# The order of TensorE's work in two attentions, planned step by step by the readers' clocks

**Profile.** One profiled execution on the slowest core, in us unless ns is written; L12 is line 12 of the kernel. 1 busy time (PEld: TensorE's weight loads), 2 busy tenths in 40 slices (PEclk: granted clock), 3 DMA queues, 4 the chain that ended last, 5 costly groups with the idle time before them and its releaser, 6 DMA issues.

```text
span 432.7 us, 6595 instructions; the slowest of 8 cores (424.3 to 432.7 us)
## 1 busy us (share of the span) xinstructions
PE 348.8 (81%) x2661; PEld 200.5 (46%) x2661; DVE 252.4 (58%) x431; ACT 163.5 (38%) x218; POOL 78.3 (18%) x150
## 2 busy tenths in 40 slices
PE   0699859978687988887989999993976798879934
PEld 0355535544333342343767775582443444444623
DVE  1755696779777666315325733344359767872363
ACT  1153405653556556475111123200420446557022
POOL 4648140211010103223121200001000000000074
PEclk9999977999899898899999999997895699998968
DMA  7142000000000601000857410000020000000001
GB/s 185 49 112 80 1 4 2 16 17 14 2 17 3 183 3 50 18 14 16 269 89 245 126 36 2 0 2 0 0 50 0 2 3 2 3 3 2 2 1 48
DMA packets 14908, 18.07 MB, mean 42 GB/s; under 512 B 4269, under 2 KB 10221, under 8 KB 14878
## 3 DMA queue, kind: packets, MB, share of 16 engines
q1 hardware_dynamic: 13214, 15.48, 12.8%
q0 software_dynamic: 1664, 2.17, 2.1%
HBM read 15.22 MB, written 0.66 MB: 37 GB/s over the span
## 4 chain that ended last, share of the span: by engine, by line
PE 59%; DVE 25%; DMA 4%; issue 4%; ACT 4%; POOL 3%; SPq 1%; POOLq 0%; DVEq 0%
DVE tops L1066 19%; PE psum L1022 12%; PE psum L1425 7%; PE psum L825 7%; PE psum L965 5%; PE psum L1009 5%; PE psum L842 4%; PE psum L988 4%; PE psum L1443 4%; PE psum L870 3%; ACT prob L1043 3%; PE psum L1228 2%; DMA x<-in_x 2%; POOL rstd L446 1%; PE psum L811 1%
## 5 line engine op out<-in xcount | busy, mean ns | idle before, releaser
L1066 DVE TENSOR_REDUCE tops<-psum 128x2 f32<-128x1024 f32 (+3 forms) x120 | 132.7, 1148 | 42.0 <-PE psum L988 41.7
L1043 ACT ACTIVATE prob<-psum 128x1024 f32<-128x1024 f32 (+3 forms) x128 | 111.4, 895 | 114.9 <-PE psum L1009 113.6
L1009 PE MATMUL psum<-qT,kT 64*128 64x512 f32 (+7 forms) x320 | 59.3, 405 | 8.2 <-DVE tops L1066 5.4
L988 PE MATMUL psum<-kT,qT 64*128 64x512 f32 (+3 forms) x288 | 61.0, 451 | 5.3 <-DVE tops L1066 3.6
L1022 PE MATMUL psum<-prob,val 128*32 128x512 f32 (+7 forms) x640 | 60.8, 502 | 0.0
L965 PE MATMUL psum<-earlier_queries,eyes 64*128 64x128 bf16 (+2 forms) x384 | 28.4, 227 | 15.9 <-DVE tops L1066 9.9
L445 POOL TENSOR_SCALAR shifted<-moments 128x1 f32<-128x1 f32 (+2 forms) x23 | 5.5, 241 | 191.3 <-DVE moments L432 190.7
L988 PEld LDWEIGHTS psum<-kT,qT 64*128 64x128 f32 x288 | 29.2, 209 | 21.1 <-issue 8.9
L1009 PEld LDWEIGHTS psum<-qT,kT 64*128 64x128 f32 x320 | 29.3, 196 | 15.6 <-DVE tops L1066 8.7
L1100 POOL DMA_DIRECT2D norm<-heads x32 | 15.9, 502 | 110.0 <-ACT heads L1052 110.0
L965 PE MATMUL psum<-later_keys,eyes 64*128 64x256 bf16 (+2 forms) x288 | 29.7, 288 | 7.1 <-DVE tops L1066 3.6
(11 more groups left out here) (115 smaller groups left out, 415.1 us busy)
## 6 DMA issues: line engine op xcount, KB each, us to landing
prob<-in_w_in SPq DMA_DIRECT2D x14, 256.0 KB, 3.4
prob<-in_w_down SPq DMA_DIRECT2D x14, 128.0 KB, 4.0
w_qkv<-in_w_qkv SPq DMA_DIRECT2D x2, 768.0 KB, 8.2
w_qkv<-in_w_in SPq DMA_DIRECT2D x6, 256.0 KB, 4.5
x<-in_x SPq DMA_DIRECT2D x2, 512.0 KB, 7.4
norm<-heads POOLq DMA_DIRECT2D x32, 32.0 KB, 1.8
scratch<-in_w_down SPq DMA_DIRECT2D x8, 128.0 KB, 5.2
normT<-inverses POOLq DMA_DIRECT2D x4, 256.0 KB, 5.0
```

The lines of the kernel that those rows point to most:

```text
L988: last = nc.tensor.matmul(psum[:, slot_bank(s) + half, (a - a0) * keys:(a - a0 + 1) * keys], qT[halves[half], g, qc, a, j * P:(j + 1) * P] ...
L1009: last = nc.tensor.matmul(psum[:, slot_bank(s) + half, (a - a0) * (q1 - q0):(a - a0 + 1) * (q1 - q0)], kT[halves[half], g, a, kb * P:(kb + ...
L1043: nc.scalar.activation(prob[:, v % PROBS, a0:a0 + per, :, 0:q1 - q0].rearrange("p a h q -> p h a q"), psum[:, slot_bank(s):slot_bank(s) + ...
L1066: nc.vector.reduce_max(tops[:, k, 0 if masked else 1, :, a0:a0 + per, j], psum[:, slot_bank(s):slot_bank(s) + 2, 0:per * keys] .rearrange( ...
```

**Old kernel.**

| | us |
|---|---|
| Time, median of 3 | 431.91 (431.0 to 449.75) |
| Profiled execution, own time | 434.51 |
| its span, slowest core | 432.7 |
| PE busy | 348.8 (81%) |
| DVE busy | 252.4 (58%) |
| ACT busy | 163.5 (38%) |
| VectorE's reductions of maxima (L1066) | 132.7 busy, 42.0 idle before them |
| ScalarE's exponentials (L1043) | 111.4 busy, 114.9 idle before them |

**Computes.**

```python
def _L0_attn_ref(x, w_qkv, b_qkv, w_out, b_out):
    ...
    scores = jnp.einsum('bhqd,bhkd->bhqk', q, k) / math.sqrt(Hd)
    causal = jnp.triu(jnp.full((S, S), -jnp.inf, dtype=scores.dtype), k=1)
    scores = scores + causal[None, None]
    attn = jax.nn.softmax(scores, axis=-1)
    out = jnp.einsum('bhqk,bhkd->bhqd', attn, v)
    out = jnp.transpose(out, (0, 2, 1, 3)).reshape(B, S, D)
    return jnp.einsum('bsd,ed->bse', out, w_out) + b_out
...
def _L1_attn_ref(hidden_states, w_qkv, b_qkv, w_proj, b_proj):
    ...
    scores = jnp.einsum('bqhd,bkhd->bhqk', q, k) * scale
    ...
    scores = jnp.where(causal[None, None], scores + bias[None], jnp.finfo(scores.dtype).min)
    attn = jax.nn.softmax(scores, axis=-1)
    out = jnp.einsum('bhqk,bkhd->bqhd', attn, v).reshape(B, S, H)
    return out @ w_proj + b_proj
...
x = x + _layernorm(_L0_attn_ref(_layernorm(x, axis=-1), ...), axis=-1)
x = x + _layernorm(_L0_ffn_ref(_layernorm(x, axis=-1), ...), axis=-1)
x = x + _layernorm(_L1_attn_ref(_layernorm(x, axis=-1), ...), axis=-1)
x = x + _layernorm(_L1_ffn_ref(_layernorm(x, axis=-1), ...), axis=-1)
```

**Patch.**

`plan` becomes a loop over a small model of three engines, `Clocks`. At each point it collects the next maxima unit, score unit, turn and value block that can go, gives each a number from when it could start and from when its reader would run dry, and takes the smallest. Values are taken one block at a time; their number is a constant that falls once more than three blocks wait. Output copies and projections are placed by the same loop. The work itself, the slots, the buffers and the way that each step waits are unchanged.

```diff
@@ -59,9 +59,12 @@
 OFFSET = 16.0
 
 SLOTS = 3
-ROWS_AFTER = 3.6
-VALUES_TOGETHER = 2
 PROBS = 4
+
+
+STREAM, DRAIN, BACK, TURN, MASK_TURN, NEVER = 2.3e3, 0.21, 0.06, 0.11, 0.1, float("inf")
+EARLY_MAXIMA, EARLY_SCORES, SCORES_WEIGHT, VALUES_AT = (1.2, 0.58), (1.2, 0.31), (0.62, 1.1), (0.54, -0.07)
+VALUES_MOST, START_WEIGHT = 3, 4.5
 
 HALF = 4
 
@@ -147,125 +150,152 @@
     return ({0: 2, 1: 2} if layer == 0 else {1: 2, 2: 2, 0: 1}).get(i)
 
 
-def maximum_cost(layer, qc, i):
-
-    _, _, per, _, _, keys = maximum_units(layer, qc)[i]
-    return 2 * per * keys / 0.96e3 + 0.15
+class Clocks:
+
+
+    def __init__(self, layer):
+        self.layer, self.tasks = layer, tasks_of(layer)
+        self.pe = self.act = self.dve = 0.0
+        self.free, self.users = [0.0] * SLOTS, [None] * SLOTS
+        self.low, self.rows, self.ready, self.used, self.sums, self.left = {}, {}, {}, {}, {}, {}
+        self.blocks, self.from_values = [], False
+        self.out, self.slot_of, self.before = [], {}, {}
+
+    def take(self, s):
+        slot = min(range(SLOTS), key=lambda each: self.free[each])
+        self.slot_of[s], self.before[s], self.users[slot] = slot, self.users[slot], s
+        return slot
+
+    def slot_free(self):
+        return max(self.pe, min(self.free) + BACK)
+
+    def pairs_cost(self, per, columns, masks):
+        turn = TURN if self.from_values else MASK_TURN if masks else 0.0
+        return per * (columns + masks) / STREAM + 0.03 + turn
+
+    def maximum(self, s):
+
+        masked, _, per, _, _, keys = maximum_units(self.layer, self.tasks[s[1]][1])[s[2]]
+        return self.pairs_cost(per, keys, masked * masked_keys(self.layer)), 2 * per * keys / 0.96e3 + 0.165
+
+    def score(self, s):
+
+        unit = score_units(self.layer, self.tasks[s[1]][1])[s[2]][s[3]]
+        _, q0, q1, diagonal = blocks_of(self.layer, self.tasks[s[1]][1])[unit[0]]
+        return self.pairs_cost(unit[2], q1 - q0, diagonal), 2 * unit[2] * (q1 - q0) * 0.84e-3 + 0.17
+
+    def score_start(self, s):
+        return max(self.slot_free(), self.rows[s[1]] if s[2:] == (0, 0) else 0.0)
+
+    def buffer_free(self, s):
+
+        if s[3] or len(self.blocks) < PROBS:
+            return 0.0
+        return self.used.get(self.blocks[-PROBS], NEVER)
+
+    def values_start(self, b):
+
+        before = self.left.get(b[0] - 2, 0.0 if b[0] < 2 else NEVER) if b[1] == 0 else 0.0
+        return max(self.pe, self.ready[b] + BACK, before + BACK)
+
+    def transpose_start(self, k):
+        return max(self.slot_free(), self.low[k] + BACK)
+
+    def step(self, s):
+
+        self.out.append(s)
+        k = s[1]
+        if s[0] == "M":
+            start, (cost, read) = self.slot_free(), self.maximum(s)
+            self.pe, self.from_values = start + cost, False
+            slot = self.take(s)
+            self.dve = max(self.dve, self.pe + DRAIN) + read
+            self.free[slot] = self.dve
+        elif s[0] == "F":
+            self.dve += 0.55
+            self.low[k] = self.dve
+        elif s[0] == "T":
+            self.pe, self.from_values = self.transpose_start(k) + 0.27, True
+            slot = self.take(s)
+            self.dve = max(self.dve, self.pe + DRAIN) + 0.2
+            self.free[slot] = self.dve
+            self.rows[k] = self.dve + 2.0
+        elif s[0] == "E":
+            start, (cost, read), buffer = self.score_start(s), self.score(s), self.buffer_free(s)
+            self.pe, self.from_values = start + cost, False
+            slot, b = self.take(s), s[1:3]
+            if s[3] == 0:
+                self.blocks.append(b)
+            self.act = max(self.act, self.pe + DRAIN, buffer) + read
+            self.free[slot] = self.ready[b] = self.act
+        elif s[0] == "V":
+            _, q0, q1, _ = blocks_of(self.layer, self.tasks[k][1])[s[2]]
+            start = self.values_start(s[1:])
+            self.pe = start + 4 * (q1 - q0) / STREAM + 0.015 + TURN * (not self.from_values)
+            self.from_values = True
+            self.used[s[1:]] = self.sums[k] = self.pe + 0.2
+        elif s[0] == "P":
+            slot = retired_by(self.layer, s[2])
+            if slot is not None and self.free[slot] != NEVER:
+                self.before[s], self.free[slot] = self.users[slot], NEVER
+            self.pe, self.from_values = self.pe + 1.8, True
+        else:
+            self.act = max(self.act, self.sums[k]) + 0.58
+            self.left[k] = self.act
+
+
+def projections_of(layer, k, n):
+
+    if k != len(tasks_of(layer)) - 1:
+        return []
+    if layer == 0:
+        return [("P", k, n - 2)] if n in (2, 3) else []
+    return {6: [("P", k, 1), ("P", k, 2)], 7: [("P", k, 3)]}.get(n, [])
 
 
 def plan(layer):
 
-    tasks = tasks_of(layer)
-    first, second, due = [], [], {}
-    seen, ends = 0.0, []
+    c = Clocks(layer)
+    tasks = c.tasks
+    maxima, scores, values, turns, outs = [], [], [], [], []
     for k, (g, qc) in enumerate(tasks):
-        units = [("M", k, i) for i in range(len(maximum_units(layer, qc)))]
-        seen += sum(maximum_cost(layer, qc, i) for _, _, i in units)
-        ends.append(seen + ROWS_AFTER)
-        if k:
-            units.insert(1, ("T", k - 1))
-        first += units + [("F", k)]
-    first.append(("T", len(tasks) - 1))
-    ends.append(ends[-1])
-    for k, (g, qc) in enumerate(tasks):
-        last = k == len(tasks) - 1
-        parts = score_units(layer, qc)
-        count, done = sum(map(len, parts)), 0
-        for n, units in enumerate(parts):
-            for i in range(len(units)):
-                second.append(("E", k, n, i))
-                due["E", k, n, i] = ends[k] + (ends[k + 1] - ends[k]) * done / count
-                done += 1
-            second += [("V", k, n)]
-            if layer == 0 and last:
-                second += [("P", k, n - 2)] if n in (2, 3) else []
-            if layer == 1 and last:
-                second += {6: [("P", k, 1), ("P", k, 2)], 7: [("P", k, 3)]}.get(n, [])
-
-    delayed, values, sums = [], [], []
-    for s in second:
-        if s[0] == "V":
-            values.append(s)
+        maxima += [("M", k, i) for i in range(len(maximum_units(layer, qc)))] + [("F", k)]
+        scores += [("E", k, n, i) for n, units in enumerate(score_units(layer, qc)) for i in range(len(units))]
+    while maxima or scores or values or turns or outs:
+        if maxima and maxima[0][0] == "F":
+            c.step(maxima.pop(0))
+            turns.append(("T", c.out[-1][1]))
+        while outs and (c.sums[outs[0][1]] <= c.act or not scores):
+            c.step(outs.pop(0))
+        offers = []
+        if turns:
+            start = c.transpose_start(turns[0][1])
+            offers.append((start, -2.0 if c.low[turns[0][1]] + BACK <= c.pe + 0.05 else 0.5, turns))
+        if maxima:
+            start, (cost, _) = c.slot_free(), c.maximum(maxima[0])
+            offers.append((start, c.dve - (start + cost + DRAIN) - EARLY_MAXIMA[layer], maxima))
+        if scores and scores[0][1] in c.rows and c.buffer_free(scores[0]) < NEVER:
+            start, (cost, _) = c.score_start(scores[0]), c.score(scores[0])
+            waits = max(c.act, c.buffer_free(scores[0])) - (start + cost + DRAIN)
+            offers.append((start, (waits - EARLY_SCORES[layer]) * SCORES_WEIGHT[layer], scores))
+        if values and c.values_start(values[0][1:]) < NEVER:
+            offers.append((c.values_start(values[0][1:]), VALUES_AT[layer] if len(values) <= VALUES_MOST else -1.5, values))
+        if not offers:
+            outs and c.step(outs.pop(0))
             continue
-        delayed.append(s)
-        if s[0] != "E":
-            continue
-        sums = [(o, left - 1) for o, left in sums]
-        if sums and sums[0][1] == 0:
-            delayed.append(sums.pop(0)[0])
-        if s[3] == 0 and len(values) > VALUES_TOGETHER:
-            for _ in range(VALUES_TOGETHER):
-                delayed.append(values.pop(0))
-                _, k, n = delayed[-1]
-                if n == len(blocks_of(layer, tasks[k][1])) - 1:
-                    sums.append((("O", k), 2))
-    second = delayed + values + [o for o, _ in sums] + [("P", len(tasks) - 1, 0)] * layer + [("O", len(tasks) - 1)]
-
...
+        _, _, taken = min(offers, key=lambda offer: START_WEIGHT * (offer[0] - c.pe) + offer[1])
+        s = taken.pop(0)
+        c.step(s)
         qc = tasks[s[1]][1]
-        if s[0] == "M":
-            masked, _, per, _, _, keys = maximum_units(layer, qc)[s[2]]
-            slot = take(s)
-            pe = at + per * (keys + 2 * masked * masked_keys(layer)) / 2.2e3 + 0.03
-            dve = max(dve, pe + 0.1) + 2 * per * keys / 0.96e3 + 0.065
-            free[slot] = dve + 0.1
-        elif s[0] == "F":
-            dve += 0.5
-            rows[("F", s[1])] = dve
-        elif s[0] == "T":
-            slot = take(s)
-            pe = max(at, rows[("F", s[1])]) + 0.3
-            dve = max(dve, pe + 0.1) + 0.15
-            free[slot] = dve + 0.1
```

(74 more changed lines are left out.)

**Estimate beforehand.** No engine is full; TensorE comes nearest, VectorE next, and they stall each other by turns. From 432 us, 16 come back in the attentions and 4 go to more changes: 420 us, between 409 and 432.

**Outcome.** New time over old: 0.9601, so faster.

The changed kernel takes 415.06 us (median of 4, 413.96 to 430.57) beside 432.38 of the kernel before in the same series: a ratio of 0.9601, 95% interval 0.9560 to 0.9642, or 17.3 us less. The 430.57 is an execution in which two cores ran at a mean granted clock of 0.88 and not 0.93, and ratios leave such executions out. The profiled execution took 415.3 us, its longest core 413.5. Instructions are the same 6595; only their order and the slots differ.

What follows compares the result with a forecast made beforehand.

Steps and rivals of the forecast that it cites:

- The place: First attention's middle stretch, 108 to 180 us: 8 of TensorE's about 15 idle us back; 4 from its rest, 4 from second.
- the cost of more changes: Both attentions: 80 value blocks in 40 pairs now mostly run singly, some 40 more changes at 0.11 us, about 4 us.
- the change that the sum named: Attentions: value blocks mostly run singly instead of in pairs, removing stretches that starve the reductions; 16 us back, about 4 lost.
- The bound: Both attentions: no engine is full; TensorE comes nearest, VectorE next, and they stall each other by turns.
- The cause that it named: First attention: two blocks' values in a row, 3.60 us from 141.47, starve VectorE's reductions, 3.37 us without work.
- the gross gain: Both attentions: 16 us back before costs, 8 from the middle stretch, 4 from the first's rest, 4 from the second.
- The forecast's way to slower: Middle stretch: planned order fixes waits in wrong places, clock falls 0.92 to 0.80, time near 440 us; slower had chance 0.11.
- the middle stretch: First attention, 108 to 180 us: TensorE idle about 15 us, of which 8 were expected back.

**Why the prediction was right, and where its reason was not.**

**The direction and the size held.** The forecast was 420 us, between 409 and 432, with 0.58 for faster by over 2%; the changed kernel took 415.06 us beside 432.38, 4.0% less. The place held too: 12 us were expected from the first attention and 4 from the second before the cost of more changes, and by medians of eight cores 14.65 and 4.3 came net. That the size came so near is partly luck, since the change that the sum named is worth little by itself and the clock, which it left out, gave some of the gain.

**The bound held.** The prediction read that no engine is full and that TensorE and VectorE stall each other by turns. VectorE's idle time before its reductions fell from 42.0 to 23.6 us at equal work, and TensorE's idle time in the first attention from 28.55 to 15.84.

**The cause that it named does not carry the gain by itself.** It held the pairs of value blocks for what starves the reductions, by a wait of 3.37 us behind 3.60 us of values. Those 3.60 us ran at a granted clock of 0.50 for the most part; at full clock a pair took 1.92 us and the wait behind it was 1.68. With single blocks in the old plan, at the old places, the kernel took 431.1 us beside 434.35 (ratio 0.9941), and VectorE was idle 40.9 us instead of 42.0: more and shorter waits replaced the long ones. On cores with one drop to half clock each, the first attention took 141.3 to 141.6 us with single blocks and 141.3 before. The main cause of the outcome is the placing of each block of values by the readers' clocks, together with an order of maxima, scores and turns chosen along with it. With that placing alone, in the old order, the kernel took 425.94 us beside 433.7 (ratio 0.9828), 9.35 of the 14.65 us of the first attention but only 0.65 of the 4.3 of the second; on cores with two drops each the first attention took 134.1 to 135.6 us beside 143.3 to 144.0, so little of this part is clock. Without it, the planner's order with single blocks at the old places took 439.95 us beside 434.35 (ratio 1.0122). There the planner ordered the other steps anew and the clock stood at 0.50 for 17 to 20 us, so this shows that the planner's rule does not pay without the placing; the changed kernel's own sequence was not tried with values elsewhere.

**The gain is not a sum of parts.** Within the new plan, putting the turns of the row maxima back behind the next task's first unit cost 5.55 us in the first attention, and TensorE's wait for the maxima there rose from 0.4 to 6.3 us; the kernel took 423.93 us beside 434.54. Some 2 of the 5.55 us are clock, by the spread between its cores (1.0 us for each 3.4 us at half clock). The same freedom for the turns, given to the old order, made it slower than the old order with the old turns (ratio 0.9923 instead of 0.9828). Which of the remaining choices between maxima and scores matters most stays open.

**The cost of more changes was not where the sum had it.** The prediction took off 4 us for some 40 more changes between values and other work. A block of 512 columns took 1.06 us alone and 1.92 us for two before, so 1.06 - 0.96 = 0.10 us more each, about as assumed; but that is already within what the stages measured net. The mis-sized term is the gross gain: 14.65 and 4.3, about 19 us, came net from both attentions, where 16 less 4 were expected.

**A term was missing: the clock.** The forecast's way to slower was a lower granted clock in the middle stretch, 0.80 for 0.92. It went the other way. Before, 1 to 4 drops to half clock of 3 to 4 us each fell into the first attention behind its first 22 us; after, none on any of the eight cores, and the same 1188 matmuls were busy 115.16 us instead of 121.45 on the slowest cores. From the two cores of the kernel before with one drop and with four, 141.3 and 148.0 us, a drop costs (148.0 - 141.3) / 3 = 2.2 us. In the new plan with paired values a core without a drop took 141.9 us and one with four 146.9, so (146.9 - 141.9) / 4 = 1.25 us each; with the turns put back it was 1.0. Three drops, the median before, then come to some 3 to 7 us of the 14.65 (an estimate: the cores may differ otherwise too, and no run forced the clock). In the second attention the two cores before without a drop were 1.5 us shorter than the six with one, of the 4.3 won there. The same holds for the step from the placing alone, with 135.0 us in the first attention and two drops on every core, to the changed kernel with 129.7 and none: 2 to 4.4 of those 5.3 us may be clock. The greater part of the whole gain is the order and the placing: the core without a drop in the plan with paired values still took 12.2 us more than the changed kernel's 129.7.

What brings a drop is not settled. On seven of the eight cores before, the clock fell to 0.50 within about 2.5 us behind a wait of TensorE of some 2 us for turned rows near 110 us; on the eighth it did not, and most other drops followed waits of at most 0.9 us. The Trainium skill, "TensorE: Matmul & The Clock Gate", section "HAM oscillation — how this bites in real kernels", says that waits for data between tiles put the array back to its low clock, so that the next tile starts slow. The traces agree in kind, on those seven cores: 0.50 behind that wait, and 1.00 from 74 us to the last values in the changed kernel, where no wait of TensorE was over 0.7 us. The waits of the skill's example are longer than those here.

**Something was given back.** Between the attentions the changed kernel took 123.75 us instead of 121.2 by medians, 2.5 us. In both kernels cores with a stretch at half clock some 25 us behind the first attention took 123.5 to 125.5 us there and the others 120.0 to 121.7; five cores had it after and three before. No run tried what brings it.

**What to carry to other kernels.**

Work that needs none of the contended slots, such as accumulating matmuls on finished inputs, can be treated as filler with a place of its own: let the readers' remaining work decide where a block goes, and not a fixed cadence. Cutting a long block in half at the same place gave 0.6% here, choosing its place 1.7%, and choosing the whole order along with it 4.0%, of which a part is clock. A plan's parts should not be judged one by one: each part taken alone was worth less than half, and two combinations of them were about 1% slower than the old plan. And before a long wait is laid to what ran ahead of it, the granted clock in that stretch is worth a look: the wait that the prediction rested on was twice as long as a like wait at full clock.

**What the runs showed of the hardware that was not expected.**

An order with shorter waits of TensorE went along with a higher clock. At 74 to 156 us the changed kernel held a granted clock of 1.00 on all eight cores, with TensorE busy 73.6 to 74.1 of 82 us, while in every other plan all cores, or all but one, had drops to 0.50 in that attention behind 74 us. That the waits bring the drops is not shown: the drops differed between cores of one run with the same program, 1 to 4 on the kernel before and 0 to 4 with the new plan and paired values. In the latter the same wait of 1.80 us for probabilities, which ended between 181 and 186 us, stands on all eight cores; four of them fell to 0.50 within 3 us behind it and four did not.
